# The residual is turned by the transposing DMA together with h, and the products that use it come one tile later

## What was changed

The two halves of the residual are laid behind those of h in one buffer, so that one transposing DMA of 128x1280 halves turns h of tile n+2 and the residual of tile n together; it is issued one place later on ScalarE, ahead of the sigmoid of tile n+3. GpSimd splits the residual in a copy of its own, ScalarE joins it in one of its own. `grad_hidden` and `grad_proj` come one tile later on TensorE, `grad_gate` and `grad_val` two tiles after their own instead of one, and VectorE's `gradients_of` one tile later. Only the last tile's residual of each step is still turned on TensorE. `t_m` has four buffers instead of two.

```diff
-        h_halves = view(4 * L + 8 * HID, 2, HID)
-        hT_halves = view(4 * L + 10 * HID, 2, HID)
+        h_halves = view(4 * L + 8 * HID, 2, HID + D)
...
-        t_m = view(o7, 2, HID)
...
+        hT_halves = view(o7, 2, HID + D)
...
+        t_m = view(o7 + 3 * HID, 4, HID)
...
+        def by_columns(halves, q):
+
+            h, dp = halves[:, q, 0:HID], halves[:, q, HID:]
+            return tuple(x.bitcast(U16).rearrange("p (u k) -> p u k", u=2) for x in (h, dp))
+
+        def by_words(x):
+            return x.bitcast(U16).rearrange("p (k u) -> p u k", u=2)
...
                 def split(n, c):
-                    if isinstance(n, int) and n < 2:
+                    if isinstance(n, int) and n == NT - 1:
+                        between_tiles(r, n)
                         return
-                    N, turned_ = r * NT + n, r * (NT - 2) + n - 2
-                    pool.wait_ge(h_turned.sem, h_turned.at(turned_ + 1 - 2))
+                    N, q = r * NT + n, c % 2
+                    h_cols, dp_cols = by_columns(h_halves, q)
+                    pool.wait_ge(h_turned.sem, h_turned.at(r * (NT - 1) + n - 1))
                     pool.sem_inc(waited.sem, 1)
-                    pool.wait_ge(tt["h"].sem, tt["h"].at(N + 1))
+                    pool.wait_ge(tt["dp"].sem, tt["dp"].at(N + 1))
                     pool.sem_inc(waited.sem, 1)
-                    pool.tensor_copy(h_halves[:, c % 2, :].bitcast(U16).rearrange("p (u k) -> p u k", u=2),
-                                     t_h[:, c % 4, :].bitcast(U16).rearrange("p (k u) -> p u k", u=2)).then_inc(h_split.sem, h_split.unit)
+                    dp_split = pool.tensor_copy(dp_cols, by_words(t_dp[:, q, :]))
+                    if isinstance(n, int) and n == NT - 2:
+                        dp_split.then_inc(h_split.sem, h_split.unit)
+                    else:
+                        pool.wait_ge(tt["h"].sem, tt["h"].at(N + 3))
+                        pool.sem_inc(waited.sem, 1)
+                        pool.tensor_copy(h_cols, by_words(t_h[:, (c + 2) % 4, :])).then_inc(h_split.sem, h_split.unit)
...
                 def turn_halves(n, c):
-                    act.wait_ge(h_split.sem, h_split.at(r * (NT - 2) + n - 1))
+                    act.wait_ge(h_split.sem, h_split.at(r * (NT - 1) + n + 1))
                     act.sem_inc(waited.sem, 1)
-                    act.wait_ge(tt["hT"].sem, tt["hT"].at(r * NT + n + 1 - 2))
+                    act.wait_ge(tt["hT"].sem, tt["hT"].at(r * NT + n + 1))
                     act.sem_inc(waited.sem, 1)
...
+                    at = HID if isinstance(n, int) and n == NT - 2 else 0
+                    act.dma_start_transpose(hT_halves[:, c % 2, at:].bitcast(U16).rearrange("p (b t) -> p b t", t=P),
+                                            h_halves[:, c % 2, at:].bitcast(U16)).then_inc(h_turned.sem, h_turned.unit)
+
+                def residual_joined(n, c):
+                    act.wait_ge(h_turned.sem, h_turned.at(r * (NT - 1) + n + 1))
+                    act.wait_ge(tt["dh"].sem, tt["dh"].at(r * NT + n + 1 - 2))
+                    nc.scalar.activation(by_words(t_dpT[:, c % 2, :]), by_columns(hT_halves, c % 2)[1], ACT.Copy).then_inc(tt["dpT"].sem, tt["dpT"].unit)
...
                 def tile_(n, c):
...
-                    turn = not (isinstance(n, int) and n == NT - 1)
-                    if turn:
-                        turn_halves(n + 1, c + 1)
+                    first, last = (isinstance(n, int) and n == x for x in (0, NT - 1))
+                    if not first:
+                        turn_halves(n - 1, c - 1)
                     if not (isinstance(n, int) and n >= NT - 2):
                         sigmoid(n + 2, c + 2)
-                    residual_turned(n, c)
-                    if turn:
-                        halves_joined(n + 1, c + 1)
+                    if not first:
+                        residual_joined(n - 1, c - 1)
+                        if last:
+                            residual_turned(n, c)
+                        else:
+                            hidden_joined(n + 1, c + 1)
...
-                        grad_gate(n - 1, c - 1)
-                        predict(n, c)
-                        grad_val(n - 1, c - 1)
-                        turn_residual(n, c)
...
+                    if not early:
+                        grad_gate(n - 2, c - 2)
+                    predict(n, c)
+                    if not early:
+                        grad_val(n - 2, c - 2)
                     if ahead:
                         hidden_b(n + 2, c + 2)
-                    grad_hidden(n, c)
-                    grad_proj(n, c)
+                    if isinstance(n, int) and n == NT - 1:
+                        turn_residual(n, c)
+                    grad_hidden(n - 1, c - 1)
+                    grad_proj(n - 1, c - 1)
...
                         hidden_of(n + 2, c + 2)
-                    gradients_of(n, c)
+                    gradients_of(n - 1, c - 1)
                     if ahead:
                         slope_m(n + 2, c + 2)
```

More of the change, by code:

```diff
@@ L350, in build @@
         t_w = view(4 * L + 7 * HID, HID)
-        h_halves = view(4 * L + 8 * HID, 2, HID)
-        hT_halves = view(4 * L + 10 * HID, 2, HID)
-        assert 4 * L + 12 * HID <= 2 * T // P * D
+        h_halves = view(4 * L + 8 * HID, 2, HID + D)
+        assert 4 * L + 8 * HID + 2 * (HID + D) <= 2 * T // P * D
         hT = view(VN_END, 2, HID)
@@ L360, in build @@
         o7 = VN_END + 10 * HID + 4 * D
-        t_m = view(o7, 2, HID)
[L362 to L365, removed]
+        hT_halves = view(o7, 2, HID + D)
+        o7 += 2 * (HID + D)
+        GR = view(o7, 3, HID)
+        GT = view(o7 + 3 * HID, 3, HC, P)
+        junk = view(o7 + 6 * HID, HID)
+        t_m = view(o7 + 3 * HID, 4, HID)
+        o7 += 7 * HID
         nsQ, nsM, nsC = (view(o7 + i * 3 * P, 3, P) for i in range(3))
@@ L510, in build, with by_steps @@
         piece_merged = diag_ready.again(NB)
-        def by_tiles(engine, body):
-            body(0, 0)
-            body(1, 1)
+        def by_steps(engine, body):
+            for n in range(3):
+                body(n, n)
             with engine.Fori(0, 3) as i:
-                for c in range(2, 10):
+                for c in range(3, 11):
                     body(8 * i + c, c)
-            for n in range(26, NT):
+            for n in range(27, NT):
                 body(n, n)
+        def by_columns(halves, q):
[3 more added lines that the diff above has]
+            return x.bitcast(U16).rearrange("p (k u) -> p u k", u=2)
         def layernorm_stats(src, n0, n1):
@@ L1157, in between_tiles @@
                 if r == 0:
-                    if n == 26:
+                    if n == 27:
                         pool.memset(fill[:, 0:10, :], 0.0).then_inc(fill_made.sem, fill_made.unit)
-                    elif n == 27:
+                    elif n == 28:
                         pool.memset(fill[:, 10:FR, :], 0.0).then_inc(fill_made.sem, fill_made.unit)
-                    elif n == 28:
+                    elif n == 29:
                         pool.wait_ge(fill_made.sem, fill_made.at(2))
@@ L1166, in between_tiles @@
                         pool.tensor_scalar(kI[:], ident[:], NS_K, None, ALU.mult).then_inc(ns["ident"].sem, ns["ident"].unit)
-                    elif n == 29:
+                    elif n == 30:
                         pool.memset(zeros, 0.0).then_inc(fill_made.sem, fill_made.unit)
-                elif n >= 26:
-                    bias_added(n - 26)
+                elif n >= 27:
+                    bias_added(n - 27)
             for r in range(STEPS):
                 def split(n, c):
-                    if isinstance(n, int) and n < 2:
+                    if isinstance(n, int) and n == NT - 1:
+                        between_tiles(r, n)
                         return
-                    N, turned_ = r * NT + n, r * (NT - 2) + n - 2
-                    pool.wait_ge(h_turned.sem, h_turned.at(turned_ + 1 - 2))
+                    N, q = r * NT + n, c % 2
+                    h_cols, dp_cols = by_columns(h_halves, q)
+                    pool.wait_ge(h_turned.sem, h_turned.at(r * (NT - 1) + n - 1))
                     pool.sem_inc(waited.sem, 1)
-                    pool.wait_ge(tt["h"].sem, tt["h"].at(N + 1))
+                    pool.wait_ge(tt["dp"].sem, tt["dp"].at(N + 1))
                     pool.sem_inc(waited.sem, 1)
-                    pool.tensor_copy(h_halves[:, c % 2, :].bitcast(U16).rearrange("p (u k) -> p u k", u=2),
-                                     t_h[:, c % 4, :].bitcast(U16).rearrange("p (k u) -> p u k", u=2)).then_inc(h_split.sem, h_split.unit)
+                    dp_split = pool.tensor_copy(dp_cols, by_words(t_dp[:, q, :]))
[5 more added lines that the diff above has]
+                        pool.tensor_copy(h_cols, by_words(t_h[:, (c + 2) % 4, :])).then_inc(h_split.sem, h_split.unit)
                     if isinstance(n, int):
```

(77 more changed lines are left out.)

## The computation

```python
h = swish(k @ gate) * (k @ val)          # k: 4096 x 128, gate and val: 128 x 512
pred = h @ proj                          # proj: 512 x 128
loss = mean((pred - v) ** 2)
for _ in range(2):
    grads = jax.grad(loss)(theta)        # of gate, val and proj
    theta = theta - LR * newton_schulz(grads)   # each matrix
```

## The kernel as it stood

| what | value |
|---|---|
| median of three runs | 1173.11 us (1171.21 to 1174.12) |
| the profiled execution's own time | 1168.75 us |
| its span | 1167.0 us |
| TensorE busy | 986.8 us, 85% |
| VectorE busy | 800.8 us, 69% |
| ScalarE busy | 530.0 us, 45% |
| GpSimd busy | 526.9 us, 45% |
| mean granted TensorE clock | 0.937 |

### One profiled run, no edit

The page is one execution under the profiler, slowest core; times in us unless marked ns, Lnnn a source line. Parts: engine busy times, 40 slices in busy tenths (PEclk is TensorE's granted clock), DMA queues, the critical chain, the costliest instruction groups (busy, mean ns, idle before and its releaser), DMA issues.

```text
span 1167.0 us, 16731 instructions
## 1 busy us (share of the span) xinstructions
PE 986.8 (85%) x5022; PEld 623.8 (53%) x5022; DVE 800.8 (69%) x1899; ACT 530.0 (45%) x977; POOL 526.9 (45%) x479
## 2 busy tenths in 40 slices
PE   4679874489876799999999999999999953999991
PEld 2356564367744444545565445445666642777661
DVE  6669998988879777777767677777658872333310
ACT  4879975665566433333323333333233321454540
POOL 7668884566436111111300111113106772677776
PEclk9789997699889999999999999999999976999996
DMA  2687862000004333223355322222101335475532
GB/s 85 189 261 233 246 220 87 0 1 1 1 1 153 117 61 57 63 54 68 67 197 203 63 54 63 58 68 45 28 19 54 119 103 151 87 146 89 102 29 22
DMA packets 129813, 107.04 MB, mean 92 GB/s; under 512 B 73551, under 2 KB 107697, under 8 KB 129233
## 3 DMA queue, kind: packets, MB, share of 16 engines
q1 hardware_dynamic: 52593, 81.77, 22.2%
q10 hardware_dynamic: 63648, 15.83, 7.4%
q0 software_dynamic: 13504, 8.62, 5.3%
HBM read 46.51 MB, written 44.80 MB: 78 GB/s over the span
## 4 chain that ended last, share of the span: by engine, by line
PE 52%; DVE 13%; POOL 10%; ACT 9%; issue 9%; DMA 4%; ACTq 1%; SPq 0%; POOLq 0%; DVEq 0%
PE banks L1819 46%; POOL out_dram L1230 3%; DMA out_dram<-arena 2%; POOL expert_in_scratch L1203 2%; PE banks L1866 1%; ACTq L1493 1%; ACT arena L1266 1%; DVE arena L767 1%; POOL arena L1181 1%; PE banks L1808 1%; POOL arena L1070 1%; POOL arena L1059 1%; DVE arena L773 1%; POOL arena L750 1%; ACT arena L1257 1%
## 5 line engine op out<-in xcount | busy, mean ns | idle before, releaser
L1819 PE MATMUL banks<-arena 128*128 128x128 f32 (+3 forms) x1480 | 384.7, 398 | 7.0 <-ACT arena L1601 5.1
L1819 PEld LDWEIGHTS banks<-arena 128*128 128x128 f32 (+1 forms) x1480 | 208.6, 192 | 111.5 <-issue 89.0
L1181 POOL COPY arena<-arena 128x1024 uint16<-128x1024 uint16 x60 | 62.4, 1040 | 343.1 <-DVE arena L2340 343.1
L1230 POOL DMA_INDIRECT out_dram<-arena x80 | 125.9, 1573 | 63.7 <-ACT arena L1591 34.9
L1486 ACT ACTIVATE arena<-banks 128x512 f32<-128x512 f32 x64 | 38.2, 597 | 175.6 <-PE banks L1819 136.8
L2333 DVE TENSOR_TENSOR arena<-banks,arena 128x512 f32<-128x512 f32 x64 | 44.3, 692 | 90.0 <-ACT arena L1486 89.8
L1819 PEld LDWEIGHTS banks<-ttt_proj_w,arena 128*128 128x128 f32 x512 | 67.1, 191 | 31.6 <-issue 30.6
L1499 ACT ACTIVATE arena<-arena 128x1024 uint16<-128x1024 uint16 x60 | 80.8, 1347 | 1.9 <-DMA arena<-arena 1.7
L1646 PE MATMUL banks<-arena 128*32 128x64 f32 (+1 forms) x1024 | 63.4, 227 | 17.6 <-DVE arena L2153 17.6
L1646 PEld LDWEIGHTS banks<-arena 128*32 128x32 f32 x1024 | 60.8, 116 | 25.8 <-DVE arena L2153 22.3
L1203 POOL DMA_INDIRECT expert_in_scratch<-arena,put_at x64 | 62.8, 981 | 23.3 <-issue 18.0
(11 more groups left out here) (355 smaller groups left out, 2033.7 us busy)
## 6 DMA issues: line engine op xcount, KB each, us to landing
band_scratch<-arena SPq DMA_DIRECT2D x32, 512.0 KB, 3.7
arena<-band_scratch SPq DMA_DIRECT2D x128, 128.0 KB, 3.1
arena<-expert_in_scratch SPq DMA_DIRECT2D x14, 589.5 KB
expert_in_scratch<-arena SPq DMA_DIRECT2D x4, 1244.5 KB
expert_in_scratch<-arena SPq DMA_DIRECT2D x5, 982.5 KB
arena<-kT_scratch SPq DMA_DIRECT2D x16, 256.0 KB, 2.7
arena<-k_scratch SPq DMA_DIRECT2D x16, 256.0 KB, 2.6
arena<-in_L_ffn_W_dram SPq DMA_DIRECT2D x16, 256.0 KB, 3.3
```

The lines of the kernel that those rows point to most:

```text
L1181: pool.tensor_copy(h_halves[:, c % 2, :].bitcast(U16).rearrange("p (u k) -> p u k", u=2), t_h[:, c % 4, :].bitcast(U16).rearrange("p (k u) ...
L1230: pool.indirect_dma_start(out=out_rows_dram, out_offset=bass.IndirectOffsetOnAxis(ap=y_at[0:r, s, j:j + 1], axis=0), in_=yo[0:r, q, j % 4, ...
L1819: return nc.tensor.matmul(out_, lhsT, rhs, start=start, stop=stop)
```

## Expected

The prediction took a cycle through four engines, over ScalarE's issue of the transposing DMA, to bound the tiles, not TensorE. From 1173 us, -2 (h's product), +13 (issue) and +3 (ends) gave 1187 us, range 1168 to 1197 us.

## Timing with the edit

Run time went up by 1.2%.

The changed kernel takes 1188.99 us (median of four runs, 1187.13 to 1190.53) against 1173.61 us (1171.21 to 1174.40): 15.4 us more, a ratio of 1.0125 with a 95% interval of 1.0105 to 1.0144. Its profiled execution took 1190.33 us and spans 1188.6 us.

A forecast was written before the change was run, and what follows sets the result against it.

The forecast's parts named there:

- 13 us for the issue: ScalarE's issue of the transposing DMA, ten blocks instead of eight: 0.22 us longer, times 60, +13 us.
- 3 us for the ends: Order of the last tiles of both gradient steps: costs some +3 us.
- a gain of 2 us: VectorE's h no longer also waiting for its product: at most some 0.03 us a tile, about -2 us over 62 tiles.
- a cycle: Gradient steps: sigmoid, silu, h, split, DMA issue, next sigmoid set the pace, 6.48 us a tile, no slack in any link.
- The prediction's own test: ScalarE's issue of the transposing DMA: if it stays at 1.25 us, the time is about 1174 us.
- GpSimd's split of the residual: On GpSimd while VectorE makes u and w: claimed to be off the cycle, with no cost in the sum.
- The 0.73 us "returned" to TensorE: TensorE's turning of the residual and wait for it, removed: 16.0 us in 22 tiles, 0.73 us each, beside the cycle.
- The strongest rival of the prediction: Cycle doesn't bind, issue doesn't grow, TensorE regains most of 0.73 us: 1128 us, half 1150; faster by over 0.3%: 0.14.

## Looking back

### Why the prediction was right, and which steps were not

The forecast was slower, 1187 us in a range of 1168 to 1197 us; 1188.99 us were measured. Direction and total hold, and so does the mechanism of the loss in the tiles. That the total came within 2 us is in part luck: one term was too large (13 us for the issue, 5.75 us measured), one too small (3 us for the ends, 7.6 us measured), a gain of 2 us never came, and a loss of some 2 us in the tiles was put at nothing.

**What bounds the tiles: shown.** The prediction said that TensorE, though it looks full, doesn't set the pace, but a cycle does: sigmoid, silu, h, GpSimd's split, ScalarE's issue of the transposing DMA, and behind that issue the next sigmoid. In both kernels each sigmoid starts 0.10 to 0.19 us after the issue ends. Four runs bear it out. With the DMA of the changed kernel cut back from ten blocks of 128 columns to eight (the residual's two left out), the issue fell by 0.10 us and the tile from 6.43 to 6.33 us (1183.24 us in all). With ScalarE's join of the residual made twice, the residual's product came 0.39 us later and the median tile stayed at 6.44 to 6.45 us (1190.04 us in all); the landing of the turned residual, the rival to the cycle, would have put all of it on the tile. With the issue moved to SyncE, and SyncE's loads of k put between, the changed kernel's tiles fell from 6.47 us in the mean to 6.29 us, every other one to about 6.04 us (1176.75 us in all), and those of the kernel before to 6.15 us (1158.86 us).

**The main cause.** The change works beside the cycle where it saves and on it where it adds. Half of the 15.4 us is the longer tile: 4.0 and 4.3 us over the two steps, from an issue that takes 1.351 us instead of 1.249 us and from 0.04 us more between silu and h (0.14 us in most tiles; single long issues make one execution's sum uncertain by about a microsecond a step). The other half is the end of each step, 3.8 us longer twice: of that the later products make 2.1 us, as the run with the later products alone shows (20.6 us from the last sigmoid to the sum of squares, against 18.5 before and 22.3 changed), since eight products instead of four follow the last residual; the other 1.7 us come ahead of the last turning, where TensorE waits 1.57 us for the turned residual of tile 29, which comes by DMA now (0.3 us of it went with the smaller DMA).

**The growth of the issue was mis-sized.** The prediction took +0.22 us a tile, 13 us in all, from the share of blocks and a guessed fixed part. The issue grew by 0.10 us, and taking that away gave back 5.75 us, of which 0.6 us were in the ends. The prediction's own test, that with an issue of 1.25 us the time would be about 1174 us, fails with it: at 1.248 us it was 1183.24 us, as the longer ends and the slower w stay. The duration is hardly a matter of size: 1.184 us, the shortest, with the residual's two blocks alone, 1.249 for eight, 1.351 for ten.

**GpSimd's split of the residual was called free, and isn't quite.** It was placed beside the cycle, while VectorE makes u and w, the slopes that stand ahead of h. It runs there, but w takes 0.766 us in the median instead of 0.692 us, and w is in the cycle. That is the 0.04 us more between silu and h; over 62 tiles it would be 2.5 us, an estimate from these rows. Taking the split and the turning by DMA back together put w back to 0.692 us and the tile to 6.29 to 6.30 us; with the smaller DMA and this split left in, w stays at 0.766 us and the tile at 6.33 us. No run takes the split away alone.

**Nothing came back from h's product.** The prediction gave 0.03 us a tile for an earlier `hidden_b`, -2 us. Between silu and h, where it was to come, the time grew, and with the later products alone the tile stays at 6.29 to 6.30 us.

**The ends were under-sized, and that made up for the issue.** +3 us were predicted for both, +7.6 us measured. What was left out is that every product moved one tile later stands behind the last residual, where nothing covers it. A first reading of this end, that the last two hidden gradients queue for one PSUM bank, fell: with a bank of its own for the last one the end stayed at 22.3 us. By the rows of that run it is the order of TensorE's program that holds the last one back; no run changed that order.

**The 0.73 us "returned" to TensorE were never lost.** The prediction read 16.0 us in 22 waits as TensorE's wait for the residual. It is the idle time of the weight load, and most of it lies under the matmul that runs meanwhile, as in this tile of the kernel before, where 0.91 us of idle end 0.09 us after the matmul does:

```profile
745.92 1.02 PE L1819 MATMUL banks<-arena 128*128 128x512 f32 x2
...
747.03 0.14 PEld L1866 LDWEIGHTS banks<-ident,arena 128*128 128x128 f32 x1 [0.91 <-DVE arena L2365]
```

With the cycle out of the way, TensorE's own work of a tile in the kernel before is 6.15 us, so it idled 0.15 us of 6.30, although the page and the chain of waits show it as busy throughout (59.87 of the 60 us from 500 to 560 us). The strongest rival of the prediction, 1128 or 1150 us, stood on that figure.

### What to carry to other kernels

Look for the loop that carries from one tile to the next across engines, and write its stations with their lengths; an engine that showed busy for 59.87 of 60 us here had 0.15 us of slack in 6.30, so work taken off it brings nothing while the cycle stands, and work taken off the cycle no more than that slack. What stands behind a DMA's issue in the program of its engine pays for the issue, here a sigmoid behind 1.25 us, so look for an engine that has nothing urgent behind it. Here that move, with SyncE's loads rearranged around it, made the kernel before 14 us faster. Moving work one tile later was free in the loop (6.29 to 6.30 us a tile) and cost 2.1 us at each step's end: count what then follows the last tile.

### What the runs showed of the hardware

GpSimd's copy of 128x256 halves and VectorE's operations slow each other when they fall together. The copy's line (duration ns min/median/max), and that of w on VectorE, in the changed kernel:

```profile
L1190 POOL COPY arena<-arena x62: 397/694/716, 403.1 to 839.7; 128x256 uint16<-128x256 uint16 x62
```

```profile
L2378 DVE TENSOR_TENSOR arena<-arena x64: 682/766/1406, 402.8 to 834.8; 128x512 f32<-128x512 f32 x64
```

The copy takes 0.40 us at 598.93, with VectorE idle, and 0.69 us in the median, beside u and w; w takes 0.77 us beside it, and 0.692 us in both kernels that lack the copy. What starts first keeps its length: u starts 0.25 us ahead of the copy (744.45 and 744.70) and has a median of 0.682 us with and without it, the copy starts under u and is longer, and w starts under the copy and is longer. Once, at 402.80, w started first, took 0.68 us, and the copy behind it 0.66 us. (Spans on GpSimd are rough: one of 0.40 us at 699.27 lies beside a w of 0.79 us.) The Trainium skill, "GPSIMD Engine Reference", section "1. Specifications", says that GpSimd's SBUF interface is shared with VectorE and that they contend when a VectorE instruction has two SBUF inputs. The trace agrees for w, which reads two SBUF operands, and for the copy beside u, which reads two as well. The split of h, 1.04 us, runs beside gradients that read PSUM and one SBUF operand, and neither is longer; once, at 406.28, it fell beside u and w, and took 1.34 us while w took 1.41 us.

The issue of a transposing DMA lasts 1.184, 1.249 and 1.351 us for two, eight and ten blocks: between these sizes nearly all of it is fixed, so turning more with one issue was cheap in issue time. The landing took 2.3, 3.1 and 3.4 us. Single issues of 2.0 and 2.3 us came up, at 708.54 and 669.08 us; their tiles took 7.09 and 7.55 us. Why they are long, no run here shows.
